# Two transformer layers on eight cores: layer 0's mask on VectorE, attention scaled by GpSimd, quantising by tiles, a shorter routing

## Chip, cores, metric

The kernel runs on the 8 cores of one Trainium2 chip. Every core works on its own tokens and nothing is exchanged between cores. The metric is the device time in microseconds of the slowest core.

## What is computed

16 sequences of 256 tokens with 128 features pass through two layers; each half layer adds its input and normalises (layer norm without weights):

```python
x = layernorm(x + L0_attention(x))   # rmsnorm; 16 heads of 64; windows of 64 tokens, each
                                     # also sees 16 memory keys; causal inside the window
x = layernorm(x + L0_ffn(x))         # 352 wide; x, the three weights and the hidden values
                                     # rounded to fp4 in blocks of 16: q(h) = grid(h/s)*s, s = max|h|/6
x = layernorm(x + L1_attention(x))   # 16 heads of 64, all 256 tokens, relative position bias
x = layernorm(x + L1_ffn(x))         # 16 experts and a shared one, 128 wide; sigmoid gates,
                                     # 8 best of 16 by score + bias, their scores / sum * 2.826
```

## The kernel before

A core takes two sequences of 256 tokens, as four tiles of 128. Everything stays in its memory; weights come in by DMA from the SP and ACT queues.

The work is cut into numbered steps such as ("S0", tile, half). `all_steps` lists them, and `TIMETABLE` (L141 on) gives each a place; `make_plan` sorts them into one list. The five engines' programs each walk through that list and do their own part of each step, with waits on semaphores (`Marks`) between them. So the order of every engine's queue is written out by hand, and an engine never does a later step before an earlier one. The steps that matter here:

- Layer 0's attention runs for 4 tiles x 2 halves of the heads (8 heads): 8 half-tile steps. `qk0` and `v0` project (split in fp32r: high x high, high x low, low x high, L550 to L552) into one of two shared PSUM banks, and ScalarE or VectorE copies the result out (`emptied_by`). S0: TensorE writes the mask into the scores' bank with a bf16 identity (L618), then adds the scores of 8 heads x 2 windows (L626); VectorE takes the maximum of each head (L1053) and adds its negative (L1056), for four heads at a time. E0: ScalarE takes the exponential (L907, twice 320 columns). T0: TensorE transposes e (L639), ScalarE copies it out (L915). V0: TensorE multiplies with the values, which have a column of ones, so that column 65 of each head is the sum (L656); VectorE divides (L1063, L1065) into o. O0: TensorE transposes o (L665), ScalarE copies it to oT (L918). P0: the output projection of a tile (L678), then the norm.
- Layer 0's FFN: `quantise_step` (L213) is a chain of eight VectorE instructions on the weights (wq), the input (qx) and the hidden values (qh); GpSimd ends each chain with a subtraction and a product (L1290, L1292 for qh). Before the change qh goes over both tiles of a sequence, 704 columns.
- Layer 1's attention runs for 2 sequences x 8 pairs of heads. qk1: eviction by ScalarE for even pairs (L895, L897), by VectorE for odd ones (L1037, L1039). S1: scores (L735); VectorE adds the bias and takes the maximum in one fused instruction (L1078). E1: ScalarE's exponential with its sum (L948). D1: VectorE's reciprocal (L1086) and scaling (L1090). T1: transposes (L751), ScalarE's copy (L915). V1: values (L769), written transposed. P1: projection.
- The weights of layer 1 and of the experts are split by ScalarE (L872, L883) and GpSimd (L1261, L1266) while the attention runs.
- The experts: `gates` and `route` (VectorE, small dependent instructions, each waited for by `chained`), combT transposes the gates in three bf16 parts, cb spreads each expert's gate over the partitions with a matmul by `pick` (L824), up, mix, hi and dn compute the experts (L977, L1196, L1210, L986, L1298, L835 to L837).

The plan interleaves: layer 0's attention of the second sequence with the FFN of the first, the FFN of the second with layer 1's attention of the first, and so on.

## Time and profile before

| | us |
|---|---|
| median of the runs shown (226.5 to 229.84) | 228.17 |
| the profiled execution | 228.37 |
| its span, slowest core (core 2) | 226.6 |
| its span, quickest core | 221.2 |
| PE busy on core 2 | 201.0 |
| DVE busy | 162.4 |
| ACT busy | 146.9 |
| POOL busy | 79.0 |

PE is TensorE, PEld its weight loads, DVE is VectorE, ACT is ScalarE, POOL is GpSimd, SP is the engine that issues most DMAs. The span runs from the first to the last instruction of a core. A timeline row gives start, duration, engine, line and shapes (out<-in); xN merges neighbours of one kind. Instructions of one engine overlap at their ends, so the distance between two starts is less than a duration. "Idle before" names what released the engine. The ends of matmuls are modelled.

### The profile page before, as it was taken

The page shows a single profiled execution, that of the slowest core. Times are in us where ns is not written, and L with a number is a line of the kernel's source. Part 1 is how long each engine was busy: PE and PEld are TensorE (multiplying, and loading weights), DVE is VectorE, ACT ScalarE, POOL GpSimd, SP SyncE. Part 2 cuts the span into 40 slices and gives each one's busy share as a digit, 9 for nine tenths or more (in the row PEclk, how much of TensorE's full clock was granted, in tenths as well). Part 3 has the DMA queues.
Part 4 walks back from the last instruction along what each step waited for, and adds up shares of the span by engine and source line. Part 5 has one row for each costly group of instructions (what it writes and reads, how often), then busy time and mean ns, then how long its engine had stood idle before and what let it go on. Part 6 is the DMA issues. An engine that isn't in the chain of part 4 may idle for free.

```text
span 226.6 us, 5298 instructions; the slowest of 8 cores (221.2 to 226.6 us)
## 1 busy us (share of the span) xinstructions
PE 201.0 (89%) x1835; PEld 163.7 (72%) x1835; DVE 162.4 (72%) x557; ACT 146.9 (65%) x401; POOL 79.0 (35%) x102
## 2 busy tenths in 40 slices
PE   7799985998997978899899999989879998999980
PEld 6677875986866766567577677867447997999970
DVE  1337994459778648989988688788872786776844
ACT  3275672436797523897939999497978394575640
POOL 1264100631260741100511804303102763574871
PEclk9999998899999999999999999999999999999995
DMA  5894599996000008000000343200000000000001
GB/s 119 191 179 127 64 130 243 196 202 106 3 3 0 3 0 297 6 3 0 0 4 0 104 143 110 90 0 3 0 3 0 0 3 1 0 3 1 3 1 46
DMA packets 9594, 13.53 MB, mean 60 GB/s; under 512 B 2480, under 2 KB 7056, under 8 KB 9568
## 3 DMA queue, kind: packets, MB, share of 16 engines
q1 hardware_dynamic: 9280, 12.67, 25.0%
q10 hardware_dynamic: 288, 0.52, 1.1%
q8 instruction: 15, 0.25, 0.5%
q14 instruction: 11, 0.09, 0.2%
HBM read 12.41 MB, written 0.79 MB: 58 GB/s over the span
## 4 chain that ended last, share of the span: by engine, by line
PE 56%; ACT 19%; DVE 14%; issue 8%; POOL 1%; DVEq 0%; POOLq 0%; ACTq 0%
ACT e L948 8%; PE shared L678 7%; PE shared L550 5%; PE outs L557 4%; PE outs L656 4%; PE shared L551 3%; PE shared L552 3%; DVE e L1090 3%; PE turned L639 3%; DVE e L1078 3%; ACT pT L915 3%; PE scores L550 2%; PE scores L551 2%; PE scores L552 2%; PE scores L735 2%
## 5 line engine op out<-in xcount | busy, mean ns | idle before, releaser
L948 ACT ACTIVATE e<-e,neg_max 128x256 f32<-128x256 f32 x64 | 31.7, 499 | 4.2 <-DVE neg_max L1078 4.2
L915 ACT ACTIVATE pT<-turned 128x512 f32<-128x512 f32 (+1 forms) x48 | 26.2, 592 | 7.5 <-PE turned L751 5.2
L1298 POOL TENSOR_TENSOR h_lo<-pT,h_hi 128x256 fp32r<-128x256 f32 x34 | 24.5, 738 | 14.4 <-ACT h_hi L986 14.0
L1078 DVE CUSTOM_DVE_ANT_0 e<-scores,bias 128x256 f32<-128x256 f32 x64 | 23.2, 419 | 3.8 <-PE scores L735 3.1
L550 PE MATMUL shared<-xT_hi,w_hi 128*128 128x256 f32 x64 | 20.2, 316 | 2.5 <-DVE xT_lo L1031 1.2
L1090 DVE TENSOR_SCALAR e<-e,inv_sum 128x256 f32<-128x256 f32 x64 | 20.5, 362 | 1.1
L751 PE MATMUL turned<-ident,e 128*128 128x128 f32 x128 | 17.7, 277 | 2.3 <-DVE e L1090 1.6
L986 ACT ACTIVATE h_hi<-pT 128x256 fp32r<-128x256 f32 x34 | 13.6, 416 | 8.8 <-DVE pT L1210 6.4
L1266 POOL TENSOR_TENSOR w_lo<-raw,w_hi 128x384 fp32r<-128x384 f32 x8 | 7.9, 1008 | 30.7 <-ACT w_hi L883 30.7
L751 PEld LDWEIGHTS turned<-ident,e 128*128 128x128 f32 x128 | 14.1, 140 | 6.2 <-DVE e L1090 4.1
L735 PE MATMUL scores<-kT,qT 64*128 64x256 f32 x128 | 18.2, 401 | 0.4 <-DVE neg_max L1078 0.2
L551 PE MATMUL shared<-xT_lo,w_hi 128*128 128x256 f32 x64 | 18.2, 285 | 0.0
L552 PE MATMUL shared<-xT_hi,w_lo 128*128 128x256 f32 x64 | 18.1, 283 | 0.0
L678 PE MATMUL shared<-w_out,oT 128*128 128x128 f32 x128 | 15.8, 278 | 1.2 <-ACT oT L918 0.8
L678 PEld LDWEIGHTS shared<-w_out,oT 128*128 128x128 f32 x128 | 14.8, 192 | 2.5 <-DVE resid L1094 1.0
L550 PEld LDWEIGHTS shared<-xT_hi,w_hi 128*128 128x128 f32 x64 | 12.4, 193 | 5.6 <-issue 1.4
L769 PE MATMUL outs<-pT,v 128*64 128x256 f32 x128 | 16.1, 387 | 0.2 <-ACT pT L915 0.2
L895 ACT ACTIVATE qT<-shared 128x256 f32<-128x256 f32 x20 | 7.6, 382 | 13.1 <-PE shared L552 12.8
L735 PEld LDWEIGHTS scores<-kT,qT 64*128 64x128 f32 x128 | 11.2, 186 | 3.9 <-issue 2.7
L1210 DVE TENSOR_TENSOR pT<-e,outs 128x256 f32<-128x256 f32 x32 | 12.4, 416 | 1.5 <-PE outs L824 0.4
L1196 DVE TENSOR_TENSOR e<-e,scores 128x256 f32<-128x256 f32 x21 | 8.4, 418 | 6.9 <-ACT e L977 6.7
L1266 POOL TENSOR_TENSOR experts_lo<-raw,experts_hi 128x384 fp32r<-128x384 f32 x9 | 8.8, 1007 | 13.1 <-ACT experts_hi L883 13.1
(199 smaller groups left out, 565.0 us busy)
## 6 DMA issues: line engine op xcount, KB each, us to landing
bias<-line_scratch SPq DMA_DIRECT2D x8, 384.0 KB, 12.3
raw<-in_w_qkv SPq DMA_DIRECT2D x10, 256.0 KB, 8.6
raw<-in_experts SPq DMA_DIRECT2D x3, 576.0 KB, 5.5
raw<-in_experts SPq DMA_DIRECT2D x2, 768.0 KB, 4.5
w_out<-in_w_out SPq DMA_DIRECT2D x2, 512.0 KB, 4.5
raw<-in_w_qkv ACTq DMA_DIRECT2D x2, 256.0 KB, 5.0
line_scratch<-ffn_hT SPq DMA_DIRECT2D x1, 511.0 KB
pick<-in_pick SPq DMA_DIRECT2D x1, 320.0 KB, 5.3
```

The source lines that it names most:

```text
L550: pe.matmul(out, a_hi[:, a_cols], b_hi[:, b_cols], start=True, stop=False)
L551: pe.matmul(out, a_hi[:, a_cols], b_lo[:, b_cols], start=False, stop=False)
L552: return pe.matmul(out, a_lo[:, a_cols], b_hi[:, b_cols], start=False, stop=True)
L678: mm = pe.matmul(bank[:, 0:P], oT[:, t % QT, c, :], tile_of(w_out, c), start=(c == 0), stop=(c == 2 * PAIRS - 1))
L735: mm = pe.matmul(scores[:, par, qt * SEQ:(qt + 1) * SEQ], qT[r, half, pair, q0:q0 + P], kT[r, half, pair, k0:k0 + SEQ], start=True, stop=True)
L751: mm = pe.transpose(tile_of(turned, c), e[:, b, q:q + P], ident[:, :])
L915: act.activation(pT[0:rows, b, part], turned[0:rows, part], ACT.Copy).then_inc(ready.sem, 1)
L948: ins = act.activation(part, part, ACT.Exp, bias=neg_max[:, b, c:c + 1], scale=-1.0, accum_out=prob_sum[:, b, c:c + 1])
L1078: dve.tensor_tensor_reduce(e[:, b, c * SEQ:(c + 1) * SEQ], scores[:, par, qt * SEQ:(qt + 1) * SEQ], bias[:, half * HALF + 2 * pair + par, ...
L1090: ins = dve.tensor_scalar(part, part, inv_sum[:, b, c:c + 1], None, ALU.mult)
L1266: pool.tensor_tensor(lo, raw[:, src], hi.bitcast(F32), ALU.subtract).then_inc(w1_ready.sem, 1)
L1298: pool.tensor_tensor(h_lo[:, g % RING, :], h[:, g % 3 * SEQ:(g % 3 + 1) * SEQ], h_hi[:, g % RING, :].bitcast(F32), ALU.subtract).then_inc( ...
```

## The change

- Layer 0's mask is no longer written by TensorE. VectorE adds it in fused instructions of 80 columns, one for each head, which also give the negative maximum; ScalarE's exponential is taken head by head with the maximum as its bias, and gives the sum. A new step D0 takes the reciprocal on VectorE and scales e on GpSimd, before T0.
- V0 swaps its operands, so that the output is already transposed and lies in one of two banks of `outs`; O0 is only ScalarE's copy. The column of ones, o and its transposes are gone.
- In layer 1, D1's scaling moves from VectorE to GpSimd; all qk1 evictions are VectorE's.
- The qh chain goes over one tile, 352 columns, so there are four instead of two; its last two instructions on GpSimd too.
- The routing has 13 dependent instructions instead of 18, and the gates two fp32r parts instead of three bf16 ones; `pick` is a 16-column matrix that the matmul reads broadcast, instead of a 320 KB load.
- TIMETABLE is another one throughout; some of its rows stand below.

```diff
-PARTS = 3
+PARTS = 2
...
-        "S0": half_tiles, "E0": half_tiles, "T0": half_tiles, "V0": half_tiles, "O0": half_tiles, "P0": each(tiles),
+        "S0": half_tiles, "E0": half_tiles, "D0": half_tiles, "T0": half_tiles, "V0": half_tiles, "O0": half_tiles, "P0": each(tiles),
...
-        "gate": each(tiles), "upper": each(tiles), "qh": each(seqs, QUANTISE_STEPS), "hT": each(tiles), "down": each(seqs),
+        "gate": each(tiles), "upper": each(tiles), "qh": each(tiles, QUANTISE_STEPS), "hT": each(tiles), "down": each(seqs),
...
-    "S0": (15, 24, 31, 36, 67, 76, 94, 98),
+    "S0": (18, 24, 40, 46, 60, 66, 97, 118),
+    "D0": (21, 38, 45, 52, 68, 93, 117, 123),
-    "T0": (27, 34, 39, 53, 81, 97, 107, 108),
+    "T0": (29, 44, 58, 61, 94, 106, 126, 132),
-    "P0": (59, 62, 121, 129),
+    "P0": (69, 70, 142, 144),
-    "qh": (104, 105, 106, 109, 110, 111, 116, 117, 160, 162, 164, 165, 168, 169, 173, 174),
+    "qh": (102, 105, 109, 111, 113, 115, 119, 125, 103, 107, 110, 112, 114, 116, 120, 130, 174, 176, 178, 180, 184,
+         190, 194, 196, 175, 177, 179, 181, 185, 191, 195, 197),
-    "turn1": (130, 192),
+    "turn1": (145, 225),
-    "D1": (151, 154, 163, 185, 186, 201, 202, 215, 223, 231, 239, 246, 250, 271, 274, 281),
+    "D1": (166, 182, 186, 202, 209, 217, 223, 236, 244, 251, 266, 270, 278, 279, 294, 298),
-    "T1": (153, 159, 172, 188, 194, 209, 213, 222, 230, 242, 248, 259, 266, 276, 278, 286),
+    "T1": (171, 193, 199, 211, 216, 226, 235, 239, 255, 259, 271, 275, 284, 292, 299, 306),
-    "route": (251, 257, 268, 275, 279, 280, 320, 328, 340, 342, 357, 358),
+    "route": (301, 302, 303, 304, 305, 308, 361, 365, 372, 377, 378, 379),
...
             if step[0] == "qk1":
-                return "ad"[step[3] % 2]
+                return "d"
...
-            sp.wait_ge(*normed.after(("norm_ffn0", SEQS - 1)))
-            sp.dma_start(pick[:, :], d["pick"]).then_inc(route_loaded, 16)
...
                     for par in range(2):
 
                         if (older := shifted0.before(step)):
-                            pe.wait_ge(*shifted0.after(older, par + 1))
-                        pe.matmul(scores[:, par, 0:4 * KEYS0], ident16[:, :], mask[:, :], start=True, stop=False,
-                                  skip_group_check=True)
...
+                    if outs0_full.number[step] == 0:
                         pe.wait_ge(mem_v_loaded, 16 * 8)
-                        pe.wait_ge(ones_set, 1)
-
-                    if (older := o0_ready.before(step)):
-                        pe.wait_ge(*o0_ready.after(older))
+
+                    if (older := outs0_full.before(step, 2)):
+                        pe.wait_ge(*o0_ready.after(("O0", *older[1:])))
                     pe.wait_ge(*pT0_ready.after(("T0", t, half)))
-                    for c in range(HALF):
-                        k = (c % 4) * 2 + c // 4
+                    for pair in range(PAIRS):
                         for w in range(2):
-                            mm = pe.matmul(outs[w * WIN:(w + 1) * WIN, k // 4, (k % 4) * VW:(k % 4 + 1) * VW],
-                                           pT[0:KEYS0, b, c * P + w * WIN:c * P + (w + 1) * WIN],
-                                           v0[0:KEYS0, t % 2, half, w, k * VW:(k + 1) * VW], start=True, stop=True)
+                            for par in range(2):
+                                h, q0 = 2 * pair + par, (par * PAIRS + pair) * P + w * WIN
+                                mm = pe.matmul(outs[par * HD:(par + 1) * HD, b, pair * P + w * WIN:pair * P + (w + 1) * WIN],
+                                               v0[0:KEYS0, t % 2, half, w, h * HD:(h + 1) * HD],
+                                               pT[0:KEYS0, b, q0:q0 + WIN], start=True, stop=True)
                     mm.then_inc(outs0_full.sem, 1)
-                elif kind == "O0":
-                    b = shifted0.number[("S0", *at)] % 2
-                    bank = start_bank(step)
-                    pe.wait_ge(*o0_ready.after(("V0", *at)))
-                    for c in range(PAIRS):
-                        mm = pe.transpose(tile_of(bank, c), tile_of(o[:, b, :], c), ident[:, :])
-                    mm.then_inc(bank_full.sem, 1)
...
-                        mm = pe.matmul(comb_of(s, n + m), pick[:, (n + m) * P:(n + m + 1) * P], combT[:, cols], start=True,
+                        mm = pe.matmul(comb_of(s, n + m), pick[:, n + m:n + m + 1].broadcast_to([ROUTED, P]), combT[:, cols], start=True,
...
-                    for par in range(2):
-                        act.wait_ge(*shifted0.after(("S0", *at), par + 1))
-                        part = e[:, b, par * 4 * KEYS0:(par + 1) * 4 * KEYS0]
-                        act.activation(part, part, ACT.Exp).then_inc(probs0.sem, 1)
+                    for c in range(HALF):
+                        act.wait_ge(*shifted0.after(("S0", *at), c + 1))
+                        part = e[:, b, c * KEYS0:(c + 1) * KEYS0]
+                        ins = act.activation(part, part, ACT.Exp, bias=neg_max[:, b, c:c + 1], scale=-1.0,
+                                             accum_out=prob_sum[:, b, c:c + 1])
+                        if (c + 1) % PAIRS == 0:
+                            ins.then_inc(exp0_ready.sem, 1)
...
-                    act.activation(oT[:, t % QT, half * PAIRS:(half + 1) * PAIRS, :], bank.rearrange("p (c q) -> p c q", q=P),
-                                   ACT.Copy).then_inc(read.sem, 1)
+                    b = outs0_full.number[("V0", t, half)] % 2
+                    if t >= QT:
+                        act.wait_ge(*bank_full.after(("P0", t - QT)))
+                    act.wait_ge(*outs0_full.after(("V0", t, half)))
+                    act.activation(oT[:, t % QT, half * PAIRS:(half + 1) * PAIRS, :],
+                                   outs[:, b, :].rearrange("p (c q) -> p c q", q=P), ACT.Copy).then_inc(o0_ready.sem, 1)
...
+                    if shifted0.number[step] == 0:
+                        dve.wait_ge(mask_loaded, 16)
                     for par in range(2):
-                        sc = scores[:, par, 0:4 * KEYS0].rearrange("p (h k) -> p h k", k=KEYS0)
-                        nm = neg_max[:, b, par * 4:(par + 1) * 4]
                         dve.wait_ge(*scores0_full.after(step, par + 1))
-                        dve.tensor_reduce(nm, sc, AX, ALU.max, negate=True).then_inc(row_max.sem, 1)
-                        dve.wait_ge(*row_max.after(step, par + 1))
-                        to = e[:, b, par * 4 * KEYS0:(par + 1) * 4 * KEYS0].rearrange("p (h k) -> p h k", k=KEYS0)
-                        dve.tensor_tensor(to, sc, nm.unsqueeze(2).broadcast_to([P, 4, KEYS0]), ALU.add)\
-                           .then_inc(shifted0.sem, 1)
-                elif kind == "V0":
+                        dve.sem_inc(passed, 1)
+                        for pair in range(PAIRS):
+                            c = par * PAIRS + pair
+                            dve.tensor_tensor_reduce(e[:, b, c * KEYS0:(c + 1) * KEYS0],
+                                                     scores[:, par, pair * KEYS0:(pair + 1) * KEYS0], mask[:, :], -1.0, 3e38,
+                                                     ALU.add, ALU.min, neg_max[:, b, c:c + 1]).then_inc(shifted0.sem, 1)
+                elif kind == "D0":
                     b = shifted0.number[("S0", *at)] % 2
-                    ps = outs[:, :, 0:4 * VW].rearrange("p a (h d) -> p a h d", d=VW)
-                    inv = inv_sum[:, b, :].rearrange("p (a h) -> p a h", a=2)
-                    dve.wait_ge(*outs0_full.after(step))
-                    dve.reciprocal(inv, ps[:, :, :, HD]).then_inc(inverse0.sem, 1)
-                    dve.wait_ge(*inverse0.after(step))
-                    dve.tensor_tensor(o[:, b, :].rearrange("p (a h d) -> p a h d", a=2, d=HD), ps[:, :, :, 0:HD],
-                                      inv.unsqueeze(3).broadcast_to([P, 2, 4, HD]), ALU.mult).then_inc(o0_ready.sem, 1)
+                    for par in range(2):
+                        four = slice(par * 4, (par + 1) * 4)
+                        dve.wait_ge(*exp0_ready.after(("E0", *at), par + 1))
+                        dve.reciprocal(inv_sum[:, b, four], prob_sum[:, b, four]).then_inc(inverse0.sem, 1)
...
-                        dve.wait_ge(*inverse1.after(step, par + 1))
-                        for c in (2 * par, 2 * par + 1):
-                            part = e[:, b, c * SEQ:(c + 1) * SEQ]
-                            ins = dve.tensor_scalar(part, part, inv_sum[:, b, c:c + 1], None, ALU.mult)
-                        ins.then_inc(probs1.sem, 1)
...
-                        chained(dve.tensor_tensor(taken[:, s, :], left[:, s, :], select[:, s, :], ALU.not_equal))
-                        chained(dve.tensor_tensor(picked[:, s, :], score[:, s, :], taken[:, s, :], ALU.mult))
+                        chained(dve.scalar_tensor_tensor(picked[:, s, :], left[:, s, :], TAKEN, score[:, s, :], ALU.is_equal,
+                                                         ALU.mult))
                         chained(dve.tensor_reduce(total[:, s, :], by_tile(picked), AX, ALU.add))
                     elif n == 3:
                         chained(dve.reciprocal(inv_total[:, s, :], total[:, s, :]))
-                        chained(dve.tensor_tensor(by_tile(picked), by_tile(picked),
-                                                  inv_total[:, s, :].unsqueeze(2).broadcast_to([P, QT, EXPERTS]), ALU.mult))
-                        chained(dve.tensor_scalar(scaled[:, s, :], picked[:, s, :], ROUTE_SCALE, None, ALU.mult))
+                        chained(dve.scalar_tensor_tensor(by_tile(scaled), by_tile(picked), ROUTE_SCALE,
+                                                         inv_total[:, s, :].unsqueeze(2).broadcast_to([P, QT, EXPERTS]),
+                                                         ALU.mult, ALU.mult))
                     elif n == 4:
 
-                        for m, (whole, after) in enumerate(((scaled, rest), (rest, rest2), (rest2, None))):
-                            part = parts[:, s * QT:(s + 1) * QT, m * EXPERTS:(m + 1) * EXPERTS]
-                            chained(dve.tensor_copy(part, by_tile(whole)))
-                            if after is not None:
-                                chained(dve.tensor_tensor(by_tile(after), by_tile(whole), part, ALU.subtract))
+                        hi, lo = (parts[:, s * QT:(s + 1) * QT, m * EXPERTS:(m + 1) * EXPERTS] for m in range(PARTS))
+                        chained(dve.tensor_copy(hi.bitcast(F32R), by_tile(scaled)))
+                        chained(dve.tensor_tensor(lo.bitcast(F32R), by_tile(scaled), hi, ALU.subtract))
...
+                elif kind == "D0":
+                    b = shifted0.number[("S0", *at)] % 2
+                    for par in range(2):
+                        pool.wait_ge(*inverse0.after(step, par + 1))
+                        part = e[:, b, par * 4 * KEYS0:(par + 1) * 4 * KEYS0].rearrange("p (h k) -> p h k", k=KEYS0)
+                        pool.tensor_tensor(part, part, inv_sum[:, b, par * 4:(par + 1) * 4].unsqueeze(2)
+                                          .broadcast_to([P, 4, KEYS0]), ALU.mult).then_inc(probs0.sem, 1)
+                elif kind == "D1":
+                    b = shifted1.number[("S1", *at)] % 2
+                    for par in range(2):
+                        pool.wait_ge(*inverse1.after(step, par + 1))
+                        for c in (2 * par, 2 * par + 1):
+                            part = e[:, b, c * SEQ:(c + 1) * SEQ]
+                            ins = pool.tensor_scalar(part, part, inv_sum[:, b, c:c + 1], None, ALU.mult)
+                        ins.then_inc(probs1.sem, 1)
...
-                    pool.tensor_tensor(hidden[:, :], hidden[:, :], h_power, ALU.subtract).then_inc(h_sub.sem, 1)
+                    part = hidden_tile(hidden, at[0])
+                    pool.tensor_tensor(part, part, hidden_tile(h_power, at[0]), ALU.subtract).then_inc(h_sub.sem, 1)
                     pool.wait_ge(*h_sub.after(step))
-                    pool.tensor_tensor(blocks(hidden[:, :]), blocks(hidden[:, :]),
-                                       h_scale[:, :].unsqueeze(2).broadcast_to([P, QT * FFN // BLK, BLK]), ALU.mult)\
+                    pool.tensor_tensor(blocks(part), blocks(part),
+                                       h_scale[:, scale_tile(at[0])].unsqueeze(2).broadcast_to([P, FFN // BLK, BLK]), ALU.mult)\
                         .then_inc(hq_ready.sem, 1)
                 elif kind == "hi":
```

## Rows read from the trace of the kernel before

**Rows 1.** The quickest core: span in us and mean granted TensorE clock.
```profile
core 5: 221.2 us, clock 0.993
```

**Rows 2.** Busy time by stage: stretch, its us, busy us (instructions) of PE, PEld, DVE, ACT, POOL, then PEclk, DMA share, GB/s.
```profile
11.00:85.00 74.00, 65.85 (x851) 54.20 (x851) 50.68 (x123) 43.02 (x97) 26.54 (x29) 0.98 0.52 97
85.00:174.00 89.00, 81.07 (x589) 59.32 (x588) 73.39 (x311) 71.59 (x222) 20.52 (x22) 1.00 0.15 49
174.00:223.00 49.00, 45.19 (x370) 43.03 (x369) 34.44 (x112) 28.67 (x78) 29.37 (x41) 0.99 0.01 2
```

**Rows 3.** The chain that ended last, in layer 1: start us, us, what.
```profile
107.79 3.93 ACT e L948 x16
```

**Rows 4.** Timeline of PE in layer 0: start us, us, what [idle before].
```profile
36.45 1.03 PE L656 MATMUL outs<-v,pT 80*64 80x65 f32 x27 [3.29 <-issue]
```

**Rows 5.** Timeline of PE in layer 0: o's transposes, values; mask, scores.
```profile
41.12 0.60 PE L665 MATMUL shared<-ident,o 128*128 128x128 f32 x4
41.65 1.15 PE L656 MATMUL outs<-v,pT 80*64 80x65 f32 x32
...
49.28 0.45 PE L618 MATMUL scores<-mask,ident 128*128 128x320 bf16 x2
49.66 0.78 PE L626 MATMUL scores<-kT,qT 64*64 64x80 f32 x32
```

**Rows 6.** ScalarE: timeline (two exponentials, a copy) and a group by form (count, busy us, mean ns).
```profile
52.94 0.82 ACT L907 ACTIVATE e<-e 128x320 f32<-128x320 f32 x2
...
107.13 0.39 ACT L895 ACTIVATE qT<-shared 128x256 f32<-128x256 f32 x1 [0.78 <-PE shared L552]
...
L915 ACT ACTIVATE pT<-turned 128x512 f32<-128x512 f32 x32 | 17.5, 594 | 5.4 <-PE turned L751 5.2
```

**Rows 7.** VectorE: timeline (scaling of o, fused form, scaling of e), then groups by form.
```profile
28.58 0.69 DVE L1065 TENSOR_TENSOR o<-outs,inv_sum 128x512 f32<-128x512 f32 x1
...
90.10 0.42 DVE L1078 CUSTOM_DVE_ANT_0 e<-scores,bias 128x256 f32<-128x256 f32 x1
...
90.45 0.42 DVE L1078 CUSTOM_DVE_ANT_0 e<-scores,bias 128x256 f32<-128x256 f32 x1
...
162.22 0.62 DVE L1090 TENSOR_SCALAR e<-e,inv_sum 128x256 f32<-128x256 f32 x2
162.75 0.16 DVE L1086 RECIPROCAL inv_sum<-prob_sum 128x2 f32<-128x2 f32 x1
...
L1053 DVE TENSOR_REDUCE neg_max<-scores 128x4 f32<-128x320 f32 x16 | 7.7, 483 | 2.4 <-PE scores L626 2.3
L1013 DVE CUSTOM_DVE_ANT_0 x_in<-X 128x128 f32<-128x128 f32 x4 | 1.0, 288 | 3.8 <-DMA X<-in_x 3.8
```

**Rows 8.** GpSimd, a group by form: product by a broadcast column.
```profile
L1292 POOL TENSOR_TENSOR ffn_hidden<-ffn_hidden,ffn_h_scale 128x704 f32<-128x704 f32 x2 | 2.8, 1390 | 0.2
```

**Rows 9.** GpSimd, groups by form: a subtraction and a copy.
```profile
L1298 POOL TENSOR_TENSOR h_lo<-pT,h_hi 128x256 fp32r<-128x256 f32 x34 | 24.5, 738 | 14.4 <-ACT h_hi L986 14.0
...
L1251 POOL COPY kT<-mem_k 128x128 f32<-128x128 f32 x8 | 2.0, 296 | 4.5 <-DMA mem_k<-in_mem_k 4.5
```

**Rows 10.** Timelines of the expert stage: two routing steps on DVE, gate spreading on PE.
```profile
196.12 0.18 DVE L1179 CAST parts<-rest 128x32 bf16<-128x32 f32 x1
196.45 0.19 DVE L1181 TENSOR_TENSOR rest<-rest,parts 128x32 f32<-128x32 f32 x1
...
209.01 0.38 PE L824 MATMUL outs<-combT,pick 80*128 80x256 bf16 x2
...
209.35 0.28 PE L836 MATMUL turned<-h_lo,experts_hi 128*128 128x256 f32 x1
209.47 0.29 PE L837 MATMUL turned<-h_hi,experts_lo 128*128 128x256 f32 x1
```

**Rows 11.** Timeline at 137 us, POOL and DVE.
```profile
135.54 2.92 POOL L1266 TENSOR_TENSOR experts_lo<-raw,experts_hi 128x384 fp32r<-128x384 f32 x3 [5.54 <-ACT experts_hi L883]
...
137.51 1.36 DVE L1090 TENSOR_SCALAR e<-e,inv_sum 128x256 f32<-128x256 f32 x2
```

148 lines of the change are left out of this document (76 added, 72 removed), and 66 rows, old and new, of the table TIMETABLE.

## The prediction, made before the changed kernel was run

> **What bounds the kernel now.** I read the spans of the cores first. The slowest core takes 226.6 us (the table above), the quickest 221.2 at a granted clock of 0.99 [rows 1]. The profiled execution took 228.37 us in all, so 1.8 us lie around the span of its slowest core; the median of the runs shown is 228.17 us, 0.2 us below it. All sums below are made against 226.6 + 1.8.
>
> Then the busy times by stage [rows 2]. TensorE is busy 65.9 of 74 us while layer 0 and its FFN run (11 to 85), 81.1 of 89 us in the stretch of layer 1's attention (85 to 174) and 45.2 of 49 us in the expert stage. No other engine is close to that in layer 0: VectorE 50.7, ScalarE 43.0, GpSimd 26.5. In layer 1's attention VectorE (73.4) and ScalarE (71.6) are close behind TensorE. So TensorE's own work sets most of the time, and what it stands idle (8.1, 7.9 and 3.8 us in the three stages) it loses to chains through the other engines. The chain of waits shows one such: 3.93 us in a row are ScalarE's exponentials of two steps of layer 1, eight with their reads of the sum, 0.49 us each [rows 3]. One loss is of another kind: TensorE stands for 3.29 us with no releaser but "issue" and starts again at 36.45 us [rows 4]. Most of the distance between this core and the quickest one may be that.
>
> **The change, part by part.** *TensorE in layer 0.* The two mask matmuls of each of 8 half-tile steps go: from their start to that of the scores 0.38 us, together 3.0 us. The four transposes of o go: 0.53 us from their start to that of the next matmuls, 4.2 us in 8 [rows 5]. The value matmuls stay 32 a step, 64 columns wide instead of 65; the score matmuls are the same. TensorE loses 7.2 us of 65.9.
>
> *ScalarE in layer 0.* Two exponentials over 320 columns (0.82 us for both) become eight over 80 columns, with a bias from memory and a sum. The trace has that form at 256 columns: 0.49 us with the reading of the sum [rows 3]. ScalarE's copies of 256 and 512 columns take 0.39 and 0.594 us [rows 6], so 0.8 ns a column, and 176 columns fewer leave 0.35 us; eight are 2.8 us. That is 2.0 us more a step, 16 us in 8, and ScalarE goes from 43 to 59 us in this stage. Bounds for one: 0.25 us (half of the 256-column one; 1.2 us more a step, 9 in all) and 0.49 us (as if length cost nothing; 3.1 more, 25 in all). That leaves ScalarE between 52 and 68 us, and the upper end would pass what TensorE has left, 58.7.
>
> *VectorE in layer 0.* A step's maxima and subtractions (four instructions of 0.48 us, so 1.9) go. Eight fused instructions replace them: at 256 columns the next starts 0.35 us after the last, and the form lasts 0.42 us at 256 and 0.288 at 128 columns, so 1 ns a column and 0.17 us at 80, or 1.35 us a step: 0.6 less. In step V0 the scaling of o (0.69 us) and a reciprocal of some 0.2 go, and two reciprocals of 0.2 (their start to that of the next instruction) come [rows 7]. That is 1.1 us less a step, 9 in all. Quantising by tiles adds eight instructions for each sequence; what is added is their fixed part, about that of the reciprocal, 0.16 us, so 1.3 us come back per sequence. Against it GpSimd's last product of the chain (1.39 us) falls to half for the second tile [rows 8], and the subtraction before it as well. I count this part as nothing; its cover is the attention of the other sequence, and without that cover it would be 1.3 us less 1.4.
>
> *GpSimd in layer 0.* Sixteen scalings of 320 columns are added. The same product by a broadcast column takes 1.39 us at 704 [rows 8]: 0.63 by length alone, 0.75 with a fixed part, 12 us on an engine busy 26.5 of 74. The wait it adds is in TensorE's transposes T0; behind them in TensorE's queue stands other work of the plan (qk0, the FFN's matmuls), for which ScalarE's and VectorE's evictions wait in turn. Up to T0 a step grows by 1.2 us (0.2 of the first fused instruction, 2.8, 0.2 and 0.75, against 1.9 and 0.82), while behind V0 0.9 us of VectorE and 0.5 of TensorE go. The two e buffers and now two output banks, where V0 waited for the one before, carry this.
>
> *Layer 1's attention.* ScalarE gives eight evictions of q and k to VectorE, two copies of 0.39 us at most [rows 6]: 4 to 6 us off the engine that the chain names. VectorE takes 16 copies of 256 columns at 0.35 us, 5.6 us, and gives the scaling away: a pair of scalings lasts 0.53 us until the next reciprocal [rows 7], so 32 of them, 17 us, go, and it falls from 73.4 to about 62. GpSimd takes 64 scalings of 256 columns by a column of scalars, a form that the trace does not have. Below: a copy of 128 columns, 0.296 us; above: a subtraction of two operands of 256 columns, 0.738 [rows 9]. I take 0.45, nearer to the copy, as it too reads one operand: 29 us (19 to 47), and GpSimd is busy 50 of 89 us (39 to 68), not the bound. A pair then takes 0.9 us and a hand-over where VectorE took 0.53: about 0.6 us later at each T1, and behind T1 in TensorE's queue stand the next scores. The new order has D1 well ahead of T1 (D1 at 166, 182, 186, 202 and T1 at 171, 193, 199, 211; before 151, 154, 163, 185 and 153, 159, 172, 188), which covers it. TensorE's work is unchanged, so at most its 7.9 us idle can come back (and below nothing if GpSimd is late, a rival below); I take 2.5, a third, because the relief is of two engines that are near their bound for only a part of the 89 us.
>
> *The expert stage.* The routing runs 13 instead of 18 dependent instructions a sequence, 0.33 us from one to the next [rows 10]: 1.7 us less, of which only a part is waited for. I take 0.8 us of 3.8 idle. The matmuls that spread the gates go from bf16 to fp32r: a bf16 pair and the fp32r one behind it take 0.34 us, and fp32r ones follow each other at 0.12 [rows 10], so three of them 0.36: nothing (0.5 us either way over 16 pairs). The 320 KB load of pick goes; nothing waits for it.
>
> **The sum.** 7.2 us off TensorE in layer 0, and 3.0 of the 16 us of ScalarE put back. I choose a fifth because ScalarE would be busy 59 of some 70 us, as large a share as TensorE's: the two hold each other up, though neither is full. Then 2.5 and 0.8. 226.6 - 7.2 + 3.0 - 2.5 - 0.8 = 219.1, plus 1.8: 221 us, 3.1% below the median.
>
> **The rivals.** *ScalarE becomes the bound of layer 0.* For it: 59 us of its work beside 58.7 of TensorE's, in an order where each waits for the other. Against it: it has 31 us idle there now [rows 2], and a new order can lay the steps into them. If half of the 16 us shows, 8 takes the place of my 3: 226 us, no change.
>
> *GpSimd's queue holds TensorE up.* GpSimd works in order. T0 and T1 now wait behind its weight splits (2.92 us for three, [rows 11]) and behind the end of each quantising chain. It decides from the point where a pair of scalings comes later than TensorE has other work, at the upper end of the price: 1.48 us and 0.2 of hand-over against 0.53 is 1.1 us, and a split of 1.0 us in front of it makes 2.1. If 6 of the 32 pairs are late by that it is 12 us, and my 2.5 of gain goes too: 235 us, slower. Against it: D1 is laid earlier, and GpSimd has a quarter to a half of the stretch free.
>
> *The shared port.* Two of VectorE's scalings took 1.36 us instead of 0.62 at 137.5 us, exactly while GpSimd ran a stretch of subtractions [rows 11]. With GpSimd busy for 40 us more, VectorE's long quantising steps (four in each of the wq, qx and qh chains, 28 in all) would meet it. At 0.4 us each for half of them it is 5.6 us on VectorE; if they stand on the path to the first turn of layer 1, the time is 226 to 227.
> The Trainium skill has this as a rule ("SBUF — State Buffer", Who interferes with whom): VectorE in a two-port mode or with two SBUF inputs, and GpSimd, lock each other out for a whole instruction. By that rule all 28 would be exposed, and the fused instructions, which read one operand from PSUM, would not.
>
> *The stall goes.* The quickest core ends 5.4 us earlier [rows 1, 4]. If the slowest one loses the stall as well, 216 us. The loads stay, so I don't count on it.
>
> That the change doesn't do what it says is no rival here: the matmuls are gone from the text of the kernel.
>
> **How the numbers follow.** Forecast 221 (own range 217 to 225): 0.50. ScalarE the bound, 226: 0.16. Shared port, 226 to 227: 0.08. GpSimd's queue, 235: 0.12. Stall gone, 216: 0.14. Faster by over 2%, about what a measurement here can tell from no change, is below 223.6 us: 0.14 and most of the forecast's half, 0.61. Within 2%: 0.26. Slower: 0.13. The range goes from 214 (the stall gone and 2 us more) to 232 (most of the way to 235).
>
> **What would show it.** Right: no matmuls with mask or o; TensorE busy about 194 us, ScalarE 159, VectorE 141, GpSimd 120; 64 exponentials of 80 columns 0.35 us apart; layer 1's first scores some 4 us earlier than now. Wrong: waits of T0 or T1 for e that name GpSimd with several us in all; ScalarE busy for over 90% of layer 0; 256-column scalings on GpSimd above 0.7 us; layer 1's first scores no earlier than now, for then the 7.2 us were given back inside layer 0.

## The result, and the profile after

The changed kernel takes 254.21 us (median, 253.11 to 256.46) against 228.78 for the kernel before (226.5 to 230.17): 1.114 times as long, with an interval of 1.109 to 1.120. The forecast was 221.

In some executions the cores of one die are granted a lower clock and take longer; the profiled one is such (die 0), so I read core 5, on die 1, which was also the core of [rows 1], and while the medians here and in the table below take in all executions, the ratios leave such ones out (1.114 is not quite 254.21 / 228.78 for that reason).

```profile
core 5: 247.8 us, clock 0.937
...
die 0 (median of its cores): 251.6 us, clock 0.843
die 1 (median of its cores): 250.5 us, clock 0.936
```

The stages, as in [rows 2] (there of core 2; busy time of each engine, then the granted clock):

```profile
11.00:85.00 74.00, 60.13 (x797) 49.69 (x795) 42.61 (x220) 57.54 (x208) 39.14 (x45) 0.93 0.48 92
85.00:174.00 89.00, 71.44 (x488) 50.46 (x488) 53.16 (x231) 54.66 (x171) 62.97 (x71) 0.96 0.13 44
```

In the stretch of layer 1's attention TensorE is busy 71 of 89 us, where it was 81, VectorE 53 and ScalarE 55, where they were 73 and 72, and GpSimd 63. Only GpSimd has more work there, and the other engines wait more. The groups of instructions name it (busy us, mean ns | idle before them, and the releaser):

```profile
L1272 POOL TENSOR_SCALAR e<-e,inv_sum 128x256 f32<-128x256 f32 x64 | 58.9, 940 | 19.0 <-DVE inv_sum L1084 18.9
L896 ACT ACTIVATE e<-e,neg_max 128x80 f32<-128x80 f32 x64 | 22.2, 356 | 4.8 <-DVE neg_max L1056 4.8
L742 PE MATMUL turned<-ident,e 128*128 128x128 f32 x128 | 21.0, 295 | 20.1 <-POOL e L1272 20.1
L1264 POOL TENSOR_TENSOR e<-e,inv_sum 128x320 f32<-128x320 f32 x16 | 12.6, 802 | 21.7 <-DVE inv_sum L1064 21.7
L1056 DVE CUSTOM_DVE_ANT_0 e<-scores,mask 128x80 f32<-128x80 f32 x64 | 11.0, 236 | 10.7 <-PE scores L624 10.4 <-issue 0.2
```

L1272 is D1's scaling, 0.94 us for 256 columns in the mean, and L742, T1's transposes, waits 20.1 us for it. The waits show what stands behind that (us in total, times, longest):

```profile
PEld turned L742 <- POOL e L1272: 26.1, 21, 3.0
ACT pT L907 <- PE turned L742: 23.1, 17, 4.0
DVE e L1076 <- PE scores L726: 22.6, 11, 6.9
```

ScalarE waits for the transposes, and VectorE for scores that stand behind the transposes in TensorE's queue.

There is a second loss, in layer 0. TensorE's timeline (start, duration) has a gap inside one S0 step, between two of its 32 equal matmuls, while layer 1's bias comes in (8 loads of 384 KB, issued at 30 us; the DMA engines are 0.92 busy from 32 to 53 us):

```profile
39.80 0.63 PE L624 MATMUL scores<-kT,qT 64*64 64x80 f32 x19
46.69 0.80 PE L624 MATMUL scores<-kT,qT 64*64 64x80 f32 x13 [6.26 <-issue]
47.42 6.27 PE L669 MATMUL shared<-w_out,oT 128*128 128x128 f32 x32
```

It is the stall of [rows 4] at another place and longer: on the eight cores 2.8 to 6.3 us near 46 us (two of them have another of 2.0 and 2.6 near 39), where the kernel before has none of 1 us or more on three cores and 1.1 to 3.3 on five.

Two more facts of the traces say what kind of stall it is. The place in TensorE's list of instructions is always the same: on all eight cores the gap comes behind the 19th of the 32 matmuls of this step, though the step starts anywhere from 39.8 to 44.0 us, and so it does in e1, e2, e10 and e12 below, which keep this order; in the kernel before it is always behind the 5th of the 32 of [rows 4]. And among the DMA packets there are some that bring in instructions (queue q8, about 16 KB each): on every core one is counted about 3 us (2.8 to 3.2) before the gap ends, on core 5 at 43.5 us, 10.5 us behind the one ahead of it. In e3, where the loads come later and the gap is gone, these two stand 4.2 us apart on core 5 (34.3 and 38.5). That fits a TensorE that has run out of instructions, since the next ones come late among the bias loads. No run changes that alone, so it is the likely cause and not a shown one. The projection behind it then takes 6.27 us at a lower clock (granted 0.76 from 32 to 53 us), where in e3 below it takes 3.84.

**Two parts of the span.** The start of layer 1's first score matmul cuts it well, because the part behind it differs little between the cores of one kernel, unless the scaling on GpSimd sets its length. In the kernel before it is 137.8 or 137.9 us on six cores, 138.9 and 139.1 on the others; in e2 and e7 below all eight lie within 0.2; in e3 they go from 153.8 to 157.2. The view of one tile on one engine gives the start of the first and of the last of these matmuls, before and after, on core 5:

```profile
L735 PE MATMUL scores<-kT,qT x128: 376/376/480, 83.4 to 159.6; 64*128 64x256 f32 x128
```

```profile
L726 PE MATMUL scores<-kT,qT x128: 376/376/793, 92.2 to 181.4; 64*128 64x256 f32 x128
```

So core 5's 26.6 us more are 8.8 ahead of that start (92.2 against 83.4) and 17.8 behind it (247.8 - 92.2 = 155.6 against 221.2 - 83.4 = 137.8). Every run below is read in these two parts, as medians over the eight cores:

| kernel | time, us | ratio to before, interval | first scores at | from there to the end |
|---|---|---|---|---|
| before | 228.78 | | 85.2 | 137.8 |
| after | 254.21 | 1.109 to 1.120 | 93.2 | 156.9 (155.6 on core 5) |
| e1 after, D1 on VectorE | 235.37 | 1.024 to 1.043 | 92.2 | 137.3 |
| e2 after, D1 one product a pair | 230.79 | 1.001 to 1.030 | 92.2 | 133.1 |
| e3 after, late bias loads | 246.28 | 1.071 to 1.097 | 85.4 | 155.2 |
| e4 before, D1 on GpSimd | 246.62 | 1.074 to 1.095 | 84.2 | 156.7 |
| e6 before, late bias loads | 232.08 | 1.003 to 1.025 | 86.1 | 137.8 |
| e7 both remedies, e2 + e3 | 225.83 | 0.974 to 0.994 | 89.5 | 133.1 |
| e8 e7, wide exponentials | 224.56 | 0.974 to 0.989 | 82.7 | 133.1 |
| e9 before, one product, late | 232.19 | none given | 85.3 | 138.4 |
| e10 after, two products a pair | 232.49 | 1.011 to 1.033 | 93.3 | 135.2 |
| e11 e7, qk0 evictions shared | 223.73 | 0.978 to 0.993 | 87.4 | 133.6 |
| e12 after, mixed pairs | 238.83 | 1.042 to 1.059 | 92.7 | 141.5 |

The ratios are each against runs of the kernel before on the same chip. A time is the slowest core's in each execution, the parts are of one profiled execution, so they needn't add up. The first part also varies from one execution to the next: e7 and e3 have the same code there and stand 4.1 us apart (see e7). Where the second part is alike on all cores, the spans of the other executions give the first as well. My estimate of it, span less second part, in the median over all cores of the executions that the ratios take in, is 92.4 us for e2, 87.4 for e7, 85.4 for e8 and 87.4 for e11; of two first parts that differ by a few us I go by these.

### The profile page after: what moved, and what is told of

Read it like the earlier page. It is cut to its first block and busy times, and to the rows that moved or that the text cites. A ratio compares the mean times of both kernels' runs of the same rounds, so it can differ in the third digit from the quotient of the medians.

```text
span 256.4 us, 5437 instructions; the slowest of 8 cores (247.8 to 256.4 us)
## 1 busy us (share of the span) xinstructions
PE 220.4 (86%) x1787; PEld 177.5 (69%) x1787; DVE 142.6 (56%) x611; ACT 160.3 (63%) x497; POOL 150.9 (59%) x186
## 5 line engine op out<-in xcount | busy, mean ns | idle before, releaser
L1272 POOL TENSOR_SCALAR e<-e,inv_sum 128x256 f32<-128x256 f32 x64 | 59.0, 941 | 21.4 <-DVE inv_sum L1084 21.4
L907 ACT ACTIVATE pT<-turned 128x512 f32<-128x512 f32 (+1 forms) x48 | 26.9, 591 | 22.7 <-PE turned L742 22.1
L742 PE MATMUL turned<-ident,e 128*128 128x128 f32 x128 | 23.7, 325 | 12.1 <-POOL e L1272 12.0
L742 PEld LDWEIGHTS turned<-ident,e 128*128 128x128 f32 x128 | 16.6, 160 | 19.0 <-POOL e L1272 18.7
L1264 POOL TENSOR_TENSOR e<-e,inv_sum 128x320 f32<-128x320 f32 x16 | 12.6, 802 | 21.8 <-DVE inv_sum L1064 21.8
L896 ACT ACTIVATE e<-e,neg_max 128x80 f32<-128x80 f32 x64 | 22.2, 354 | 4.2 <-DVE neg_max L1056 4.2
L726 PE MATMUL scores<-kT,qT 64*128 64x256 f32 x128 | 22.6, 482 | 0.0
L982 ACT ACTIVATE h_hi<-pT 128x256 fp32r<-128x256 f32 x34 | 13.7, 416 | 9.9 <-DVE pT L1206 8.7
L760 PE MATMUL outs<-pT,v 128*64 128x256 f32 x128 | 19.5, 456 | 0.0
L554 PE MATMUL shared<-xT_hi,w_lo 128*128 128x256 f32 x64 | 19.1, 299 | 0.0
L553 PE MATMUL shared<-xT_lo,w_hi 128*128 128x256 f32 x64 | 19.1, 298 | 0.0
L669 PE MATMUL shared<-w_out,oT 128*128 128x128 f32 x128 | 18.8, 315 | 0.0
L669 PEld LDWEIGHTS shared<-w_out,oT 128*128 128x128 f32 x128 | 18.1, 229 | 0.6 <-issue 0.6
L1056 DVE CUSTOM_DVE_ANT_0 e<-scores,mask 128x80 f32<-128x80 f32 x64 | 11.0, 236 | 10.6 <-PE scores L624 10.3
L760 PEld LDWEIGHTS outs<-pT,v 128*64 128x64 f32 x128 | 9.8, 162 | 8.2 <-issue 4.0
```

What stands on the lines that cost most here:

```text
L553: pe.matmul(out, a_hi[:, a_cols], b_lo[:, b_cols], start=False, stop=False)
L554: return pe.matmul(out, a_lo[:, a_cols], b_hi[:, b_cols], start=False, stop=True)
L669: mm = pe.matmul(bank[:, 0:P], oT[:, t % QT, c, :], tile_of(w_out, c), start=(c == 0), stop=(c == 2 * PAIRS - 1))
L726: mm = pe.matmul(scores[:, par, qt * SEQ:(qt + 1) * SEQ], qT[r, half, pair, q0:q0 + P], kT[r, half, pair, k0:k0 + SEQ], start=True, stop=True)
L742: mm = pe.transpose(tile_of(turned, c), e[:, b, q:q + P], ident[:, :])
L760: mm = pe.matmul(outs[par * HD:(par + 1) * HD, b, 0:SEQ], v1[:, s * QT + kt, half, k * HD:(k + 1) * HD], pT[:, b, keys], start=(kt == 0), ...
```

## Experiments

**D1 back on VectorE (e1_d1_vector).** VectorE scales behind each reciprocal, as before; the rest is the changed kernel.

```diff
                         dve.reciprocal(inv_sum[:, b, two], prob_sum[:, b, two]).then_inc(inverse1.sem, 1)
+                        dve.wait_ge(*inverse1.after(step, par + 1))
+                        for c in (2 * par, 2 * par + 1):
+                            part = e[:, b, c * SEQ:(c + 1) * SEQ]
+                            ins = dve.tensor_scalar(part, part, inv_sum[:, b, c:c + 1], None, ALU.mult)
+                        ins.then_inc(probs1.sem, 1)
```

> The changed kernel with one part undone: D1's scaling of layer 1 is VectorE's again, the order and everything else stay. Theory (GpSimd's scaling at 0.94 us each, 1.88 us a pair against 0.53 on VectorE, sets the pace of layer 1): the scores to transposes stretch of layer 1 falls from 99 us to about 84, TensorE stands less and its clock stays up, and the time is 234 to 241 us. Rival (the new order of steps is what costs): the stretch stays above 95 us and the time above 249 us.

235.37 us, 18.8 less than the changed kernel and within the theory's 234 to 241. The part behind the first scores is back at 137.3; the part ahead of them is not (92.2). On VectorE one scaling lasts 395 ns in the mean:

```profile
L1088 DVE TENSOR_SCALAR e<-e,inv_sum 128x256 f32<-128x256 f32 x64 | 22.6, 395 | 1.1
```

**One product a pair (e2_d1_one_product).** GpSimd keeps the work, in another form.

```diff
-                        for c in (2 * par, 2 * par + 1):
-                            part = e[:, b, c * SEQ:(c + 1) * SEQ]
-                            ins = pool.tensor_scalar(part, part, inv_sum[:, b, c:c + 1], None, ALU.mult)
+                        part = e[:, b, 2 * par * SEQ:(2 * par + 2) * SEQ].rearrange("p (c k) -> p c k", k=SEQ)
+                        ins = pool.tensor_tensor(part, part, inv_sum[:, b, 2 * par:2 * par + 2].unsqueeze(2)
+                                                 .broadcast_to([P, 2, SEQ]), ALU.mult)
```

> The changed kernel, D1 still on GpSimd, but each pair of scalings by a column of scalars becomes one product of 512 columns by a broadcast column. The layer 0 form takes 0.72 us at 320 columns and 1.39 at 704, so 1.05 us is expected for 512, against 1.84 for the two. Theory (the price of GpSimd's form sets layer 1): 32 pairs x 0.8 us less, of which about 60% shows, and the time is 240 to 245 us. Rival (that GpSimd is in the path at all, with its hand-over and its queue, is what costs, whatever the price): 251 us or more.

```profile
L1271 POOL TENSOR_TENSOR e<-e,inv_sum 128x512 f32<-128x512 f32 x32 | 32.5, 1038 | 19.9 <-DVE inv_sum L1084 19.9
```

A pair costs 1.04 us in place of 1.84, the part behind the first scores falls to 133.1 on every core, less than with the work on VectorE, and the time to 230.79, below both of the cases that I had written down (240 to 245, and 251 or more). T1 still waits for GpSimd, but for less: on core 5 its matmuls and weight loads together wait 11.1 us in 25 waits, where it was 46.1 in 40. I had expected 60% of the saved time to show, and nine tenths of it did.

**Late bias loads (e3_bias_late).** SP issues the bias loads only after the first sequence's last P0.

```diff
             sp.wait_ge(line_stored, 16)
+            sp.wait_ge(*bank_full.after(("P0", QT - 1)))
```

> The changed kernel with the eight bias loads (384 KB each) issued only when the output projection of tile 1 is done, about 50 us instead of 30. Theory (TensorE's stall of 3 to 6 us near 41 us, with no releaser but issue, is its instruction supply waiting behind these loads, and half clock follows): the stall falls below 1 us on all cores, TensorE's clock stays full to 55 us, and the time falls by 5 to 9 us, to 245 to 249. Rival (the stall comes anyway, or the time is taken back by layer 1's chain): 252 to 255 us.

246.28 us, 7.9 less, as the theory had it (245 to 249). No core has a stall of 1 us put down to issue any more; the same 32 matmuls and the projection behind them, on core 5:

```profile
40.82 0.79 PE L625 MATMUL scores<-kT,qT 64*64 64x80 f32 x32
41.54 3.84 PE L670 MATMUL shared<-w_out,oT 128*128 128x128 f32 x32
```

The first scores come at 85.4 instead of 93.2, the rest stays at 155.2.

**The move alone (e4_before_d1_gpsimd).** The kernel before with L1272's loop on GpSimd and nothing else (e1's edit, reversed).

> The kernel before with one part of the change: D1's scaling on GpSimd with the changed kernel's instruction, in the order of before. Theory (GpSimd's scaling is the cause): 242 to 250 us, with waits of the transposes of e for GpSimd of 20 us or more. Rival (only the new order exposes it): 228 to 232 us.

```profile
L1264 POOL TENSOR_SCALAR e<-e,inv_sum 128x256 f32<-128x256 f32 x64 | 59.0, 941 | 16.0 <-DVE inv_sum L1086 16.0
```

246.62 us: 156.7 behind the first scores, 18.9 more than before, in the old order and with the old evictions. The loss needs nothing else of the change, and the new order's earlier D1 hides about 1 us of it at most (17.9 from e1 to e3 in the new order, 18.9 in the old). The weight loads of T1's transposes wait 20.1 us for GpSimd here on core 7.

**Both remedies (e7_product_and_late).** The edits of e2 and e3 together.

> The changed kernel with both remedies: D1's scaling on GpSimd as one product of 512 columns for each pair (230.8 us alone) and the bias loads of layer 1 waiting for P0 of the first sequence (246.3 alone, 7.9 less than the changed kernel). If the stall of TensorE near 40 us and GpSimd's price are two separate losses, what the second remedy gave comes again in the main: layer 1's first scores some 6.6 us earlier on core 5 (92.2 became 85.6), so 223 to 225 us, and no gap of TensorE put down to issue above 1 us. If the late loads only helped because a GpSimd-bound layer 1 could start earlier, the rest of layer 1 will take the gain back: 228 to 231.

225.83 us, between the two expectations and 1.6% below the kernel before (2.6 to 0.6). The part behind the first scores is 133.1 again, so nothing took the gain back there; but they start at 89.5, not at 85.4, though the code ahead of them is that of e3. Part of that is this one execution: by the estimate above they start at 87.4. So with the cheap product the late loads give 5.0 us (92.4 to 87.4, and as much in the times), where e3 gave 7.9. One core, 6, also has a gap of 2.1 us put down to issue, at 38.4 us, which I had expected on none.

On core 5 of the profiled execution most of the difference from e3 is there early. From 11 to 32 us the granted clock is 0.84 where it was 1.00 in e3; layer 0's first scores start at 16.9 instead of 15.4, and the first row below at 63.0, where the same matmuls of e3 start at 60.3. Over the cores it is alike: in that stretch the clock is below 1.00 on five cores of e7 and on two of e3, and those two are among the three latest of e3 (87.3 and 89.9). Then TensorE waits for ScalarE's copy of the transposed e, and the next stretch runs at half clock (granted 0.57 from 68 to 74 us):

```profile
63.04 1.15 PE L655 MATMUL outs<-pT,v 80*64 80x64 f32 x32
66.42 1.98 PE L655 MATMUL outs<-pT,v 80*64 80x64 f32 x32 [2.23 <-ACT pT L908]
68.33 1.93 PE L638 MATMUL turned<-ident,e 128*80 128x128 f32 x8
```

The first row's 32 value matmuls take 1.15 us, the same 32 behind the wait 1.98. But e3 has this wait too (2.22 us, then 1.75 for the 32), so of the 4.0 us between the two on core 5 it adds only about 1.3. Why the clock fell early in one execution and not in the other isn't shown.

**The kernel before with late loads (e6_before_late).**

> The kernel before with the same late bias loads and nothing else. Its stalls were 0.5 to 3.4 us by core. If the time is the slowest core's stall, 225 to 227 us (3.3 less on core 2, as in the rival of the prediction called the stall goes); if another core or another wait ends as late, 227 to 229; above 229 would mean that the loads now come too late for layer 1's first scores. It gives the reference for the kernels with both remedies, since those have the late loads too.

232.08 us, 1.4% more (0.3 to 2.5), and for none of the three reasons. The part behind the first scores is 137.8, and those wait for no bias. The early stalls of [rows 4] are still there on three cores (1.1 to 1.9 us near 35 us; in e9, which has the late loads too, on six), so they weren't these loads'. And on cores 2 and 3 there is a new one, right behind where the loads now are: near 67 us, with the clock at half from 68 to 74 us on core 3 (granted 0.50); their first scores start at 90.6 and 91.2.

```profile
63.70 1.45 PE L704 MATMUL shared<-ffn_wT,ffn_xqT 128*128 128x352 f32 x4 [0.51 <-ACT ffn_hidden L937]
67.39 2.00 PE L657 MATMUL outs<-v,pT 80*64 80x65 f32 x32 [2.23 <-issue]
```

**Wide exponentials (e8_wide_exp).** e7 with layer 0's exponentials as two of 320 columns; the subtraction of the maxima is left out and the reciprocal reads the maxima.

```diff
-                    for c in range(HALF):
-                        act.wait_ge(*shifted0.after(("S0", *at), c + 1))
-                        part = e[:, b, c * KEYS0:(c + 1) * KEYS0]
-                        ins = act.activation(part, part, ACT.Exp, bias=neg_max[:, b, c:c + 1], scale=-1.0,
-                                             accum_out=prob_sum[:, b, c:c + 1])
+                    for par in range(2):
+                        act.wait_ge(*shifted0.after(("S0", *at), 4 * par + 4))
+                        part = e[:, b, par * 4 * KEYS0:(par + 1) * 4 * KEYS0]
+                        act.activation(part, part, ACT.Exp, scale=-1.0).then_inc(exp0_ready.sem, 1)
```

> e7 with layer 0's exponentials as in the kernel before: two of 320 columns a step, no bias and no sum (the output leaves out the subtraction of the maxima, and the reciprocal reads the maxima in the sum's place; all else and the order are as in e7). ScalarE is busy 0.93 of the stretch from 11 to 32 us in the changed kernel and TensorE falls from 20.9 to 18.1 us there. If the 64 small exponentials are what costs layer 0 its gain, layer 1's first scores come 4 to 7 us earlier than in e7 and the time is 4 to 7 us less, about 217 to 220. If they lie beside other work, as the prediction had it in the main (3 us put back), 2 to 3 us less. If layer 0's time is set by the order or by the wait on GpSimd's product, within 1 us of e7.

In the profiled execution the first scores come at 82.7, 6.8 us before those of e7. By the estimate over all executions it is 85.4 against 87.4, so 2 us, which goes with the 1.3 us by which the time fell, to 224.56; both miss the expectation of 4 to 7. The least disturbed core of each execution gives more: 79.5 to 81.4 us, where e7 has 85.0 to 86.0. So ScalarE's exponentials hold layer 0 up by some 5 us where nothing else does, and most of it is lost again: in this kernel there are stalls on six cores (1.5 to 3.4 us), and core 7, with two of them (3.27 and 3.44), ends last at 222.4 while core 4, which has none, ends its span at 212.6. TensorE and ScalarE of core 4 from 11 to 32 us, first in e7, then here:

```profile
11.00:32.00 21.00, 17.02 (x194) 13.73 (x194) 13.90 (x73) 17.49 (x71) 10.56 (x17) 1.00 0.84 131
```

```profile
11.00:32.00 21.00, 20.15 (x292) 16.74 (x293) 16.04 (x93) 14.64 (x38) 11.38 (x18) 1.00 0.86 162
```

TensorE (first number behind the length) rises from 17.0 to 20.2 us, ScalarE (the fourth) falls from 17.5 to 14.6.

**The kernel before with one product (e9_before_product_late).** The edits of e4, e2 and e3 on the kernel before.

> The kernel before with D1's scaling on GpSimd as one product of 512 columns for each pair, and late bias loads: layer 0, the evictions and the order are those of before. Against the kernel before with late loads alone it shows what the move costs by itself at 1.04 us a pair. If the new order's distance between D1 and T1 is what made that bearable, 4 us or more above it (230 and up). If 1.04 us a pair is short enough in either order, within 2 us of it, and then what separates it from e7 is layer 0, the evictions and the order together.

138.4 us behind the first scores, 0.6 more than in e6. The four times spread from 227.97 to 233.94, too far to set them against e6's. At 1.04 us a pair the move alone costs next to nothing in the old order, and it gives nothing either. So the 133.1 of e2 needs the rest of the change as well, the new order, the evictions and the shorter routing: with D1 on VectorE they give 0.5 us (e1), with the cheap product 4.7. No run separates these three.

**Two products a pair (e10_two_products).** Two instructions a pair, as in the change, but of the product's form.

```diff
-                            ins = pool.tensor_scalar(part, part, inv_sum[:, b, c:c + 1], None, ALU.mult)
+                            ins = pool.tensor_tensor(part, part, inv_sum[:, b, c:c + 1].broadcast_to([P, SEQ]), ALU.mult)
```

> The changed kernel with D1's scaling on GpSimd still as two instructions of 256 columns a pair, but each a product of two operands with the scalar's column broadcast, in place of the operation with a column of scalars (0.94 us). From 0.72 us at 320, 1.04 at 512 and 1.39 at 704 columns the straight line gives 0.60 at 256, so a pair is 1.2 us against 1.84. If it is the form of the operation that is dear, 0.58 to 0.62 us each, and the stretch from layer 1's first scores to the end stays at 133 to 136 us (133.1 with one product, 155 in the changed kernel), 230 to 233 us in all. If two instructions or two hand-overs a pair are dear whatever their form, 0.8 us or more each, and that stretch is above 145.

```profile
L1272 POOL TENSOR_TENSOR e<-e,inv_sum x64: 611/613/895, 96.7 to 172.6; 128x256 f32<-128x256 f32 x64
```

Smallest, median and largest are 0.611, 0.613 and 0.895 us; in the changed kernel the same view gives 0.915, 0.923 and 1.353:

```profile
L1272 POOL TENSOR_SCALAR e<-e,inv_sum x64: 915/923/1353, 95.8 to 189.2; 128x256 f32<-128x256 f32 x64
```

The part behind the first scores is 135.2 and the time 232.49, both as in the first case. It is the form that is dear, not the count of instructions; and as even the shortest of the 64 scalings takes 0.915 us, it isn't a collision with another engine that stretches them.

**Mixed pairs (e12_mixed_pairs).** The first pair of each D1 in e2's form, the second in the change's.

> The changed kernel with the first pair of each D1 as one product of 512 columns (1.04 us) and the second as two operations with a column of scalars (1.84 us): 2.9 us a step between 2.1 (stretch to the end 133.1 us) and 3.7 (155). If each us of GpSimd on a step shows in full (a chain of two e buffers that is bound by its own length), about half way, 142 to 146 us. If there is a threshold that the order's slack sets, and 2.9 is still under it, 133 to 137; if it is over, near 150.

238.83 us, 141.5 behind the first scores, just below the 142 to 146 of the half-way case, which is nearest. By GpSimd's time for one D1 step (two pairs) four kernels make a curve: e2 2.08 us (two of 1.04), 133.1; e10 2.45 (four of 0.613), 135.2; e12 2.89 (1.04 and two of 0.923), 141.5; e3 3.69 (four of 0.923), 155.2. Over 16 steps GpSimd's work grows by 5.9, 7.0 and 12.8 us from one to the next, and the part to the end by 2.1, 6.3 and 13.7. From 2.1 to 2.5 us a step two thirds of the growth are hidden; from there on nearly every microsecond shows.

**qk0's evictions shared (e11_qk0_shared).** e7 with every other q and k eviction of layer 0 on VectorE, where it had one in four.

```diff
-                return "d" if step[3] == PAIRS - 1 else "a"
+                return "da"[step[3] % 2]
```

> e7 (one product, late bias loads) with half of layer 0's q and k evictions on VectorE and half on ScalarE, where VectorE had a quarter at the same number of steps; the order is unchanged. ScalarE is the fullest engine from 11 to 32 us and VectorE has a third of that stretch free. If ScalarE's total in layer 0 is what holds TensorE up, some 3 us of it leave and layer 1's first scores come 1 to 3 us earlier (89.5 median over the cores in e7), 223 to 225 us in all. If what counts is only where the exponentials stand in a step's chain, or if VectorE is as full, no change within 1 us. The stretch behind the first scores must stay 133.1.

223.73 us, ratio 0.985 (0.978 to 0.993) where e7 has 0.984: beside the kernel before on their chips, they can't be told apart. The first scores come 2.1 us earlier (87.4) in the profiled execution, but over all executions they stand at 87.4 in both kernels, so ScalarE's relief gives nothing that shows. The rest is 133.6 on seven cores, not 133.1 as it had to be. It is the lowest time of this study; its interval, like e7's, excludes the kernel before, but neither shows a gain of 2%.

## Why the prediction was wrong

*The step that failed* is the price of GpSimd's 256-column scaling. I took 0.45 us, between a copy of 128 columns and a subtraction of 256, and thought the form nearer to the copy as it reads one operand. It takes 0.92, a quarter above the upper bound of 0.738; a pair 1.84 us, where VectorE took 0.53 and the upper end had 1.48. The rows that I had were of other forms: the product by a broadcast column, whose 1.39 us at 704 columns [rows 8] I used rightly for layer 0 (0.75 forecast, 0.72 at best, 0.80 in the mean), would have been 0.61 here, as e10 shows. The operation with a column of scalars wasn't in the trace, and bounds from other forms didn't hold it. The Trainium skill ("GPSIMD Engine Reference", 3.1) explains the price of GpSimd's `tensor_tensor` by a floor from reading two inputs, 2.6 cycles an element where the best loops take 1.8. One would take the one-operand form for the cheaper by that; here it is the other way round, 0.61 us for the product and 0.92 for the one-operand form, and the measurement decides.

*The rival "GpSimd's queue"* had the mechanism and the place: T1 behind GpSimd's scaling, the next scores behind T1. It had a chance of 0.12 and 235 us, because I let 6 of 32 pairs be late by 2 us. With the true price it isn't a few pairs: e3 against e7, which differ in nothing else, puts it at 22.1 us (155.2 against 133.1), or 0.69 us for each of 32 pairs, of the 0.80 that they grew. The cover that I named, D1 laid well ahead of T1, hides about 1 us of it: e4 loses 18.9 in the old order, e3 against e1 17.9 in the new.

*Layer 1's attention and the experts* were forecast 3.3 us shorter (2.5 and 0.8). With a scaling that costs about what I assumed (1.04 us a pair against my 0.9) they are 4.7 shorter (137.8 to 133.1). The last of layer 1's score matmuls splits this, here in e2 on core 5:

```profile
L726 PE MATMUL scores<-kT,qT x128: 376/376/480, 92.4 to 164.2; 64*128 64x256 f32 x128
```

From the first to the last it is 71.8 us, where it was 76.2 before, and from there to the end 61.2 against 61.6. So attention gives 4.4 in place of 2.5 and what follows 0.4 in place of 0.8: the mechanism held, on a price that wasn't there, and both sizes were off. e1 and e9 add what I hadn't seen: neither the rest of the change nor the move gives this alone.

*Layer 0* was forecast 4.2 us shorter: 7.2 off TensorE, 3.0 put back. Without the stall (e3) the first scores come at 85.4, against 85.2 in the kernel before: nothing. The exponentials' size was right, 0.345 us from one to the next:

```profile
24.02 0.36 ACT L896 ACTIVATE e<-e,neg_max 128x80 f32<-128x80 f32 x1
24.27 0.19 ACT L896 ACTIVATION_READ_ACCUMULATOR e<-e,neg_max 128x1 f32 x1
24.37 0.35 ACT L896 ACTIVATE e<-e,neg_max 128x80 f32<-128x80 f32 x1
```

What of ScalarE's 16 us comes to the path is less sure: I took a fifth, 3.0, and the rival "ScalarE the bound" had 8. e8 puts it at some 5 us on the least disturbed cores (6.8 in the profiled execution) and at 2 in the median of all, where the stalls take the rest. So 3.0 may be too small; 5 in its place would account for 2 of the 4.2 us that are missing, and where the others went isn't shown.

*The busy times* on core 5: ScalarE 158.6 us (forecast 159), VectorE 140.8 (141), GpSimd 151.1 (120, as its price was wrong), TensorE 202.6 (194; part of it ran at a lower clock).

*The stall.* I said that the loads stay, so I wouldn't count on it to go. It got worse instead, which no case of mine had: 7.8 us ahead of the first scores and 7.9 in the time go with the late loads in e3, 5.0 in the time from e2 to e7. I took it as it stood, though a gap without a releaser in the program [rows 4] has no reason to keep its place and length when the list of instructions and the loads around it move.

*The shared port* played a small part. VectorE's busy time came as forecast, and its fused instructions of 80 columns start 0.16 us apart, forecast 0.17. But on core 5 a product of D0 on GpSimd meets VectorE's last long quantising step of the weights near 36 us, and both are longer: 1.86 us where the shortest of that product is 0.72, and 1.87 where the step took 1.33 in the kernel before. So it is on six cores; on cores 2 and 3 neither is longer (0.72 and 1.31). My estimate from the means of the quantising steps is some 1.5 us more on VectorE in all, where the rival had 5.6; what it cost in time isn't shown.

So where the time came from, by the medians of the table: 8.0 us ahead of the first scores, of which 7.8 go with the late loads in e3 (5.0 by e2 and e7), and 19.1 behind them, which are 22.1 for the scaling's form less 4.7 for the rest of the change, and 1.7 that I can't assign. (The parts are of the profiled execution, where they add up to 27.1 while the times differ by 25.4; on core 5 the part behind the first scores grew by 17.8, which leaves 0.4.)

## What to carry to other kernels

Before moving an operation to another engine, find that very form (operands, scalar source, size) in a trace, or treat its price as unbounded above; here another spelling of the same product takes two thirds of the time, and 22 us hang on it. Where every step waits for one engine with two buffers, time against the price has a knee: measure where it lies, since below it most of a dearer operation is hidden and above it all of it shows. A gap with no releaser is not a constant: see whether it always comes behind the same instruction, and what the DMA queues bring in just then; and cut the span at a point behind it, and compare the parts, over more than one execution where a part varies, or it hides what the change did.

## What the runs showed of the hardware

- GpSimd, fp32, 128 partitions: multiplication by a column of scalars 0.92 us at 256 columns; by a broadcast operand 0.61 at 256, 0.72 at 320, 1.04 at 512 columns.
- TensorE stands for up to 6.3 us in the midst of a run of equal matmuls, without a releaser, in a stretch where the DMA engines are 0.92 busy. It does so behind the same matmul on every core (the 19th of 32), and a packet of the instruction queue q8 is counted about 3 us before it goes on. Delaying 3 MB of loads removed it in e3, while in e6 the same edit added one near 67 us. That TensorE waits for its next instructions is likely by this, and not tested by itself.
- Behind the waits of 2.2 us in e7 (for ScalarE) and e6 (issue) stands a stretch at about half clock, the lower of its two levels, 1.2 and 2.4 GHz (granted 0.57 and 0.50 from 68 to 74 us; 32 matmuls in 1.98 us instead of 1.15), so a stall can cost more than its length.
- GpSimd's product of 320 columns (0.72 us) took 1.86 and VectorE's quantising step of 1120 columns (1.33 us before) 1.87 where the two met, on six of eight cores.
